# The LoRA product at the front, 17 warm-up products, and new engine orders in a two-layer attention and FFN kernel

## The edit

The two loads of the LoRA operands move from behind the masks to right behind the first weight chunk. The LoRA product moves from behind the first tile's first turns to between the transposes of tiles 0 and 1. The start has 14 warm-ups in place of 10, the gap before the second transpose 3 in place of 8, and the first tile's first four maxima steps none in place of two each. All five orders are written anew; their first lines follow.

```diff
-WARM_START, WARM_SECOND, WARM_MAXIMA = 10, 8, 2
+WARM_START, WARM_SECOND = 14, 3
...
     "tensor": spelled("tensor",
-        "ccddddgwhhhghhihhhgicjjjdhjhjjhcdghjjhhkihdgjjhkhhjjjhijhjgmmjjhhkknnjjjhohomkihjhjhjhjhjjhjdjjjhhkgjjmkihhjjh"
+        "cwcddddgghhhhhihhhgicjjhdhjjjhcdgjhjjhhkihdgjhjjkihhjjhjhjgjmmjhkhhjjhnkhnoohmkihjhjhjhjhjdhjjjhkgjjkihjhjjhjj"
...
     "vector": spelled("vector",
-        "ababIIccIIddeafedfdehhhebhhfhhhabcdhhehfcdhhhlfehfdhhhhhlmmehhlnnhhomhhhhhhfdhhlepmhhhhhfhhnnloqhphhhqrhhmlshh"
+        "abcabIIIIdcdeafedfdeahhhhhfbbhhhcehdhhfcedhhhehfldfhhhhhlmmhhhnhenlohmhhhhhhfdhhlphhhhmeqhhhnfnlohphhhqhmrlhhms"
...
     "scalar": spelled("scalar",
-        "IbIbccIIffgfgifwbgcijjIbjjcjgfIijfjjgjjjjijjgjjjnnjjIjifjjjjjjjjjjgjiIjjjfjjjjjnjnjjjjgqijIjjjrqjjjjIjjjjjjnsj"
+        "bcIIbIIcffggfIwibbgicjjfjjjcIgifjjjfgjjijjjgjjjnInjjjiIjjfjjjjjjgjijjjjjjjIjjjnnfjjqgjijjjjjjIrqjjjjjjIjjrjsj"
...
     "gpsimd": spelled("gpsimd",
-        "aadddadaeedddIIIeedppIqqIIIIpAAqDdpqADdADdDdIIpqpq"),
+        "aaddddaaIdddIedIIeepepIqIIqpAAIqDdpqADdADdDdIIpqpq"),
     "sync": spelled("sync",
-        "HiiHiiHHiiHiHHHHHiJJiiiiJJJJ"),
+        "HiiHiiHHiiHHiHHiHHiiJJJiiJJJ"),
...
             chunk(0)
+            sp.dma_start(cores_sb, cores_t).then_inc(lora_loaded, 16)
+            sp.dma_start(bw_sb, bw_t).then_inc(lora_loaded, 16)
             chunk(1)
...
             sp.dma_start(seen_sb[:, BANK - QB:BANK], tail).then_inc(masks_loaded, 16)
-            sp.dma_start(cores_sb, cores_t).then_inc(lora_loaded, 16)
-            sp.dma_start(bw_sb, bw_t).then_inc(lora_loaded, 16)
             tile(2)
...
                         pe.wait_ge(masks_loaded, 16 * 5)
-                    if at[:2] == [0, 0]:
-                        keep_warm(WARM_MAXIMA, sel_sb[:], sel_sb[:].unsqueeze(1).to_broadcast([P, BANK // P, P]))
                     natural(*at)
```

More of the change, by code:

```diff
@@ L233 @@
     "tensor": spelled("tensor",
-        "ccddddgwhhhghhihhhgicjjjdhjhjjhcdghjjhhkihdgjjhkhhjjjhijhjgmmjjhhkknnjjjhohomkihjhjhjhjhjjhjdjjjhhkgjjmkihhjjh"
-        "jjhjhkkhjjjhnjnjoojhjjgkkihjjhjhrkjhjjhmjjjsjjhhjjmkknjjjhjjnoojrukkisvJurjjjvjjJjjjmkkjjjsjjCjjjCnkkDmdnoouvJ"
-        "DrGdsCgvuGJDhghhChdhiDhGdhgjGhjjhhjjhijjjhhkhjhjjjhjgkihjjhjhkkjhjjmjhjjhjjhjjhjkkimjjjnnjjkkjjjojjjojjjkkjjjr"
+        "cwcddddgghhhhhihhhgicjjhdhjjjhcdgjhjjhhkihdgjhjjkihhjjhjhjgjmmjhkhjhjjnkhnoohmkihjhjhjhjhjdhjjjhkgjjkihjhjjhjj"
+        "hjmhjjjhkkhnjnjoogjhjjkihjhjhjrjjhjmkkhjjhjmjsnjnjjrkkjjsjjjhhjjooukikvuJjjjvjmjjJjjjrkkjjsjjCCjjjnkkDmdnuoovJ"
+        "DrGdsCgvuGJDhghhChdhDihGdghGhjjhjjhjhkihhjjjghhjjhjjhjkihjjjhhkkjjmjhjjhjjhjjhjkkijmjjjnnjjkkjjjojjjojjjkkjjjr"
         "jjjjkkmmnnoosvurJsvuJ"),
     "vector": spelled("vector",
-        "ababIIccIIddeafedfdehhhebhhfhhhabcdhhehfcdhhhlfehfdhhhhhlmmehhlnnhhomhhhhhhfdhhlepmhhhhhfhhnnloqhphhhqrhhmlshh"
-        "mnthnorpqstJrlAJBABsmCCltnmnDEopdeqFJABrDEfstFCdefJAhBhhDEChFdhehDEfFhdehhhhfhhhhhlhhhlhmhhhhmlnnopqrlmmnnopsq"
+        "abcabIIIIdcdeafedfdeahhhhhfbbhhhcehdhhfcedhhhehfldfhhhhhlmmhhhnhenlohmhhhhhfdhhlphhhhmeqhhhnfnlohphhhqhmrlhhms"
+        "trnnshhtlopqJABmJABrsCnltCmDEFnopdeqJAfDBrsECFtdefJAhDBhhEChFhdehDfEFdhehhhhfhhhhhhhlhhlmhhhhmlnnopqrlmmnnopsq"
         "trJstJ"),
     "scalar": spelled("scalar",
-        "IbIbccIIffgfgifwbgcijjIbjjcjgfIijfjjgjjjjijjgjjjnnjjIjifjjjjjjjjjjgjiIjjjfjjjjjnjnjjjjgqijIjjjrqjjjjIjjjjjjnsj"
-        "jIjjnIjjuriqsjujrjjjjjjBBjjjsjjjCjjnCDdnuFqfrDGBdFsCgufGDgBCFdiDfGFdgGjjjjjifjjjjjjjgjijjjjjjjjjjjIIjjjijjnjjj"
-        "jjnjjjjjjjqjjjjjrjjnnsqursu"),
+        "bcIIbIIcffggfIwibbgicjjfjjjcIgifjjjfgjjijjjjgjjjnInjjjiIjjfjjjjjjgjijjjjjjjIjjjnnfjjqgjijjjjjjIrqjjjjjjIjjrjsj"
+        "jnnjjjjjuisIjjqjujjjjjBrjjjBjjCsCjjjnDduFnqfDrGBdCsFgufGDgBCFdDifGFdgGjjjjjfijjgjjjjjjijjjjjjjjjjjIIjjjijjjnnj"
+        "jjjjjjjjjjqjjjjrjjjnnsqursu"),
     "gpsimd": spelled("gpsimd",
-        "aadddadaeedddIIIeedppIqqIIIIpAAqDdpqADdADdDdIIpqpq"),
+        "aaddddaaIdddIedIIeepepIqIIqpAAIqDdpqADdADdDdIIpqpq"),
     "sync": spelled("sync",
-        "HiiHiiHHiiHiHHHHHiJJiiiiJJJJ"),
+        "HiiHiiHHiiHHiHHiHHiiJJJiiJJJ"),
 }
```

## What the kernel has to compute

```python
# attn_a: rotary base 1e6, 32 query heads on 8 key heads of 16, causal; attn_b: base 1e4, no biases
x = x + attn_a(layernorm(x), w_qkv, b_qkv, w_dense, b_dense)
x = x + ffn(layernorm(x), W_base, b_base, A_w, B_w, router_w, cores)
x = x + attn_b(layernorm(x), Wq, Wk, Wv, Wo)
x = x + ffn(layernorm(x), W_base, b_base, A_w, B_w, router_w, cores)   # x: 4 x 512 x 512

def ffn(x, W_base, b_base, A_w, B_w, router_w, cores):     # 8 experts, rank 16
    result = einsum('bsd,od->bso', x, W_base) + b_base
    ax = einsum('bsd,rd->bsr', x, A_w)
    probs = softmax(einsum('bsd,ed->bse', x, router_w))
    per_expert = einsum('bsr,erq->bseq', ax, cores)
    mixed = einsum('bseq,bse->bsq', per_expert, probs)
    return result + einsum('bsr,or->bso', mixed, B_w) * 2.0
```

## Baseline

| what | value |
|---|---|
| time, median of 3 runs | 228.49 us (227.62 to 229.18) |
| the profiled execution | 227.69 us, span 225.9 us on the slowest core |
| TensorE (PE) busy | 212.6 us, 94% of the span |
| VectorE (DVE) busy | 159.5 us, 71% |
| ScalarE (ACT) busy | 140.8 us, 62% |
| chain that ended last | PE 77%, DVE 7%, DMA 6%, ACT 4% |

### Its profile

The page is one execution under the profiler, slowest core; times in us unless marked ns, Lnnn a source line. Parts: engine busy times, 40 slices in busy tenths (PEclk is TensorE's granted clock), DMA queues, the critical chain, the costliest instruction groups (busy, mean ns, idle before and its releaser), DMA issues.

```text
span 225.9 us, 4025 instructions; the slowest of 8 cores (223.4 to 225.9 us)
## 1 busy us (share of the span) xinstructions
PE 212.6 (94%) x1374; PEld 153.8 (68%) x1374; DVE 159.5 (71%) x482; ACT 140.8 (62%) x299; POOL 71.2 (32%) x88
## 2 busy tenths in 40 slices
PE   6499989999999999999999999999999999798993
PEld 5379767876667556567669659998875665454881
DVE  1298976999979899599544645777889996234551
ACT  2462687678747586796936791397396869475140
POOL 3914618209062200266341612253220007111020
PEclk9799999999999999999999999999999999999998
DMA  5897003000500020023161000000000000100011
GB/s 128 245 225 230 3 3 96 3 1 1 192 6 3 0 74 0 0 73 99 44 176 37 25 0 3 0 0 4 1 1 6 0 1 0 51 0 1 3 44 49
DMA packets 7252, 10.32 MB, mean 46 GB/s; under 512 B 2144, under 2 KB 3760, under 8 KB 7232
## 3 DMA queue, kind: packets, MB, share of 16 engines
q1 hardware_dynamic: 7232, 10.06, 15.5%
HBM read 8.91 MB, written 0.52 MB: 42 GB/s over the span
## 4 chain that ended last, share of the span: by engine, by line
PE 77%; DVE 7%; DMA 6%; ACT 4%; SPq 2%; issue 2%; POOL 0%; DVEq 0%; ACTq 0%
PE scores L896 12%; PE ctx_ps L915 11%; PE work L795 10%; PE work L865 9%; PE work L812 9%; PE work L818 8%; PE work L814 8%; PE scores L901 4%; DMA probs<-in_w 4%; DVE work L1110 3%; DMA QT<-minus_max 2%; PE work L997 1%; ACT QT L609 1%; PE work L998 1%; SPq L444 1%
## 5 line engine op out<-in xcount | busy, mean ns | idle before, releaser
L687 ACT ACTIVATE probs<-scores 128x512 f32<-128x512 f32 (+1 forms) x128 | 66.2, 571 | 24.1 <-PE scores L896 12.7
L896 PE MATMUL scores<-QT,KT 128*128 128x512 f32 (+1 forms) x128 | 46.2, 428 | 1.2 <-DMA QT<-minus_max 1.2
L865 PE MATMUL work<-KT,QT 128*128 128x384 f32 (+11 forms) x144 | 42.2, 380 | 0.9 <-ACT KT L666 0.6
L1110 DVE CUSTOM_DVE_ANT_0 work<-work,seen_sb 128x288 f32<-128x288 f32 (+7 forms) x64 | 34.7, 609 | 2.9 <-PE work L865 2.7
L865 PEld LDWEIGHTS work<-KT,QT 128*128 128x128 f32 x144 | 25.5, 190 | 8.4 <-DVE rowmax L1110 2.0
L915 PE MATMUL ctx_ps<-probs,V 128*32 128x512 f32 (+1 forms) x256 | 29.9, 573 | 0.0
L525 POOL TENSOR_TENSOR rstd<-veps,neghalf 128x1 f32<-128x1 f32 x14 | 7.8, 558 | 65.7 <-DVE veps L1035 65.7
L896 PEld LDWEIGHTS scores<-QT,KT 128*128 128x128 f32 x128 | 23.5, 190 | 7.0 <-DMA QT<-minus_max 2.1
L544 POOL TENSOR_TENSOR rot<-qk,sin_sb 128x160 f32<-128x160 f32 (+1 forms) x24 | 13.8, 593 | 32.4 <-DVE qk L1056 23.3
L1114 DVE TENSOR_REDUCE rowmax<-work 128x2 f32<-128x128 f32 (+7 forms) x48 | 20.0, 464 | 2.8 <-PE work L874 2.6
L812 PE MATMUL work<-w_hi,xT_hi 128*128 128x384 f32 (+1 forms) x64 | 20.3, 334 | 0.7 <-DVE w_lo L1197 0.3
(11 more groups left out here) (124 smaller groups left out, 436.7 us busy)
## 6 DMA issues: line engine op xcount, KB each, us to landing
stage<-in_w SPq DMA_DIRECT2D x6, 384.0 KB, 3.5
stage<-in_wd SPq DMA_DIRECT2D x4, 512.0 KB, 4.3
stage<-in_wf SPq DMA_DIRECT2D x2, 536.0 KB, 5.6
x_sb<-in_x SPq DMA_DIRECT2D x4, 256.0 KB, 5.8
probs<-in_w SPq DMA_DIRECT2D x2, 384.0 KB, 9.0
x_own<-x_sb SPq DMA_DIRECT2D x4, 128.0 KB, 2.7
out_x<-x_own SPq DMA_DIRECT2D x2, 256.0 KB, 2.1
b_sb<-in_b SPq DMA_DIRECT2D x1, 384.0 KB, 8.5
```

Source lines behind the costliest of these rows:

```text
L687: nc.scalar.activation(probs[:, s % RING, lo:hi], scores[:, s % SCORE_BANKS, lo:hi], ACT.Exp).then_inc(exp_done, 1)
L865: ins = nc.tensor.matmul(bank(unit)[:, 0:len(gs) * keys], QT[:, n % QRING, q, j * P:(j + 1) * P], KT[:, layer, gs[0]:gs[-1] + 1, 0:keys], ...
L896: ins = nc.tensor.matmul(scores[:, s % SCORE_BANKS, lo:hi], KT[:, layer, g, i * P:(i + 1) * P], QT[:, n % QRING, g // 2, lo:hi], start=Tru ...
L1110: drained(nc.vector.tensor_tensor_reduce(bank(unit)[:, 0:keys], bank(unit)[:, 0:keys], seen[:, BANK - keys:BANK], 1.0, MASKED, ALU.add, AL ...
```

## Measured

The edit cost 2.3% of the run time.

The changed kernel takes 233.63 us (median of 4 runs, 232.96 to 233.81); the kernel before takes 228.11 us in the same comparison. The ratio is 1.023, with a 95% interval of 1.0185 to 1.0275: 5.5 us slower, where 1.6 us less was forecast.

A forecast was written before the change was run, and what follows sets the result against it. TensorE's chain ahead of 34 us was taken to bound the change: 3.0 us removed, less 0.7 us wait, 0.2 us loads and 0.5 us drains, nets 1.6 us off 228.5, so 226.9 us, range 225.1 to 228.9.

The forecast's parts named there:

- nearly neutral: Engine orders after 34 us: the tail of the new orders is almost the old one, so it moves the end little.
- TensorE is full from 34 us on: After the first tile's maxima: TensorE 26.00 us busy of 26.00, so the end moves by what changes ahead of 34 us.
- VectorE's drains: First tile's maxima: drains on VectorE and ScalarE set the pace, giving back an estimated 0.5 us.
- 1.9 us was to be gained: Ahead of the first tile's maxima: four pairs of warm-up products removed from TensorE's chain, 1.9 us saved.
- removed from that chain: TensorE's chain to the first maxima: LoRA product, 1.05 us, and four warm-up pairs, 1.9 us, go; 3.0 us saved.
- The danger that the prediction named: Before the first products: some 3 us idle halves the clock, about 1.1 us late; 229.6 us if drains swallow the saving.
- The 0.2 us for the LoRA loads: Front of the chain: two small LoRA loads ahead of the first weight matrix's last quarter cost 0.2 us.
- The wait ahead of the second half's turns: First tile: second half's slots ready only at about 24.4 us, first half's turns end at 23.70; about 0.7 us waiting.

## Review

### Why the prediction was wrong

**The main cause is the new orders, which the prediction took for nearly neutral.** It held that TensorE is full from 34 us on, and that the end moves by what changes ahead of that: the LoRA product, the warm-ups and one wait. With all of the change but the new orders the kernel took 229.85 us in one execution, 2.2 us more than the kernel before on that chip (227.67 us); with them it took 233.63 us. The cores say the same: 227.0 us in the median of 44 with the old orders, 225.0 us before the change, 230.5 us with the new orders, and the ranges with old and new orders (223.6 to 228.8 us, 229.6 to 232.0 us) don't meet. So 3.3 to 3.8 of the 5.5 us come from the orders, and the other 1.7 to 2.2 us from the moved LoRA product and the missing warm-ups together. Nor was TensorE full from 34 us on: up to 60 us it idled 1.20 us on the slowest core, at a mean clock of 0.90.

**The one step of the orders that was traced is GpSimd's split of the first output-projection chunk.** It was moved from 51.85 to 31.45 us, into the time of the first tile's row maxima. It lasts 2.35 us there, and VectorE's subtraction beside it 2.08 us where the median is 0.425 us; TensorE then waits 1.26 us for the maxima behind it. With the split alone moved back, the time went from 233.63 to 232.45 us (232.96 to 233.81 and 231.49 to 232.65 us over the executions); with the warm-up products restored as well, from 232.47 to 230.50 us, where the intervals of the ratios to the kernel before don't overlap. The prediction read VectorE's drains by their busy time (9.31 of 11.30 us) and gave them 0.5 us; it did not ask what GpSimd would newly do beside them. The Trainium skill, "SBUF — State Buffer", section "Who interferes with whom", says that a VectorE instruction with two inputs in SBUF contends with a GpSimd instruction that reads SBUF. The Trainium skill, "SBUF — State Buffer", section "Summary: rules for kernel authors", adds that the one that issues second is blocked until the first has finished. The trace agrees: the subtraction ends 0.28 us after the split, on a core where it needs 0.42 us by itself, and on a core where it started 0.02 us ahead of the split it took 0.41 us and the next subtraction was held for 2.37 us. The Trainium skill, "SBUF — State Buffer", section "Who interferes with whom", also says that a reduction on this chip never contends; here too the trace agrees, since the changed kernel's row maxima over 128x512 took 0.67 to 0.68 us each beside such a split and 0.68 to 0.69 us each with GpSimd idle.

**The LoRA product and the warm-up products were counted as work saved, 3.0 us; they were not saved.** Without its eight warm-ups ahead of the maxima, and nothing else changed, the old kernel took 229.07 us where it takes 228.34 (ratio 1.0044, interval 1.0021 to 1.0067): about 1.0 us lost where 1.9 us was to be gained. On most cores the granted clock fell to 0.50 around 30 us, so that maxima ran at 1.2 GHz. TensorE waited 0.41 us ahead of the first maxima in that kernel; with the old orders and the LoRA product moved away as well, it waited 1.45 to 1.47 us at the same place. The wait grew by the 1.05 us of the LoRA product, which had stood in a gap. The step that failed is "removed from that chain": the eight products held the clock for the work behind them, and the LoRA product filled a wait.

**The danger that the prediction named came true on the slowest core, and was worth less than what it left out.** It gave 1.1 us to a first product at half the clock after an idle TensorE. On the slowest core of the changed kernel TensorE idled 3.20 us, the clock was 0.50 from about 12 to 18.5 us, products started 0.32 us apart instead of 0.17, and the first turns (the transposes of Q and K) began 1.6 us late (24.32 against 22.74). On the other cores the clock was 0.66 to 1.00 from 13 to 18 us, and over all eight the turns began 0.45 us late in the median. With eleven more warm-ups there the clock stayed at 1.00 and the time at 233.85 us; with the eight ahead of the maxima put back instead it was 233.83 us, with both 232.47 us. Why these refills won so little is not shown; the waits for VectorE that stand behind them, 0.5 to 1.8 us for the row maxima, may have taken what they won. The 0.2 us for the LoRA loads did not show on the weight quarter behind them: ScalarE began its last part at 14.4 us in the median of the cores, before the change at 14.6.

**The wait ahead of the second half's turns was seen, but not its size.** It was put at 0.7 us, from the subtraction that fills the slots. It measured 1.45 us. In the trace it ended not with that subtraction (26.08 us) but with VectorE's next drain, which reads the last QKV product out of PSUM (26.60 us): a turn needs a free PSUM bank too, and this drain frees it.

**What stays open.** With the warm-ups restored and the split moved back, the clock is nearly full and the time, 230.5 us, still 2.4 us above the kernel before. How much of that is the moved LoRA product, and which other steps of the orders cost the rest, was not isolated.

### What to carry to other kernels

When orders are rewritten, look for what each engine newly does beside another, not only at how busy each is: here a split on GpSimd that moved into an idle stretch held a VectorE subtraction almost for its whole length, and with it what waited for that. Count a filler product on TensorE with the clock of the work behind it: removing eight of them made a kernel about 1.0 us slower. Ask of a product taken out of a chain whether the next one can start earlier: a 1.05 us product left a wait that was 1.05 us longer. And read a change on all cores: the slowest core's turns came 1.6 us late, the median core's 0.45.

### What the runs showed that was not expected

In the changed kernel VectorE's subtraction was held to the end of GpSimd's split on all eight cores: its longest instance was 2.07 to 2.48 us, against medians of 0.424 to 0.426 us. With the warm-ups put back at one place or the other, the hold changed with the order of the two: 0.92 to 0.97 us for a subtraction that met only the split's end, and 2.37 us for the next, smaller subtraction where the first was ahead of the split.

The clock fell without a long idle stretch. In the old kernel without the warm-ups ahead of the maxima, TensorE was busy 3.39 of the 4.00 us from 24 to 28 us, its longest wait there 0.41 us, and the granted clock was 0.50 from 28 to 34 us; in the old kernel with them it was busy 4.00 of 4.00 us on the core shown and the clock stayed at 1.00.
